# Values stored as word pairs, another start of GpSimd, and other counts of second masks and signs in a graph attention kernel

**Profile.** One profiled execution on the slowest core, in us unless ns is written; L12 is line 12 of the kernel. 1 busy time (PEld: TensorE's weight loads), 2 busy tenths in 40 slices (PEclk: granted clock), 3 DMA queues, 4 the chain that ended last, 5 costly groups with the idle time before them and its releaser, 6 DMA issues.

```text
span 990.1 us, 25032 instructions
## 1 busy us (share of the span) xinstructions
PE 868.1 (88%) x10064; PEld 777.6 (79%) x10064; DVE 728.5 (74%) x1052; ACT 596.1 (60%) x464; POOL 156.9 (16%) x91
## 2 busy tenths in 40 slices
PE   2898489888898888988889895889898899999997
PEld 1787489888898888988889885567677678787875
DVE  6543798999999999999999995374763765464643
ACT  1567899888988889788898870265442421212120
POOL 4000111122201222022220213031111000000000
PEclk9899689999999999999999998798877999999999
DMA  7476111011110111101111012532011000000001
GB/s 298 141 247 244 55 44 45 4 44 46 44 45 3 44 46 44 45 3 44 46 44 45 3 45 60 191 128 75 32 33 43 1 1 25 18 21 21 12 32 43
DMA packets 20106, 59.56 MB, mean 60 GB/s; under 512 B 2946, under 2 KB 5602, under 8 KB 16163
## 3 DMA queue, kind: packets, MB, share of 16 engines
q1 hardware_dynamic: 20002, 57.98, 16.5%
HBM read 49.45 MB, written 4.33 MB: 54 GB/s over the span
## 4 chain that ended last, share of the span: by engine, by line
PE 73%; DVE 12%; issue 7%; ACT 4%; DMA 2%; DVEq 1%; ACTq 0%; SPq 0%
PE bank L1379 12%; PE bank L1380 12%; PE bank L1538 9%; PE bank L1551 9%; PE bank L1384 8%; DVE masks L956 5%; PE bank L1387 4%; PE bank L1412 4%; PE bank L1446 3%; PE bank L1322 3%; ACT signs L667 3%; PE bank L1520 2%; PE bank L1456 2%; DVE sums L968 1%; PE bank L1327 1%
## 5 line engine op out<-in xcount | busy, mean ns | idle before, releaser
L667 ACT ACTIVATE signs<-s_bc,s 128x2048 int8<-128x2048 f32 x224 | 427.6, 1989 | 60.6 <-DVE masks L956 57.4
L1379 PE MATMUL bank<-vals,masks 128*128 128x99 bf16 x2560 | 255.5, 210 | 58.4 <-DVE sums L968 42.9
L1379 PEld LDWEIGHTS bank<-vals,masks 128*128 128x128 fp8e4 x2560 | 240.1, 100 | 65.6 <-issue 61.1
L1380 PE MATMUL bank<-vals,masks 128*128 128x99 bf16 x2560 | 255.6, 212 | 0.0
L1380 PEld LDWEIGHTS bank<-vals,masks 128*128 128x128 fp8e4 x2560 | 240.8, 98 | 0.0
L1384 PE MATMUL bank<-vals,masks 128*128 128x198 bf16 x1536 | 206.9, 249 | 0.0
L1387 PE MATMUL bank<-vals,edges 128*128 128x99 bf16 x1536 | 204.8, 206 | 0.0
L956 DVE TENSOR_TENSOR masks<-edges,signs 128x1024 int32<-128x1024 int32 x128 | 180.5, 1420 | 13.7 <-DVE signs L950 4.7
L1387 PEld LDWEIGHTS bank<-vals,edges 128*128 128x128 fp8e4 x1536 | 149.0, 97 | 0.0
L1384 PEld LDWEIGHTS bank<-vals,masks 128*128 128x128 fp8e4 x1536 | 147.9, 96 | 0.3
L797 ACT ACTIVATE h_full<-bank 128x512 f32<-128x512 f32 x64 | 38.3, 598 | 139.3 <-PE bank L1538 134.5
(11 more groups left out here) (192 smaller groups left out, 1269.0 us busy)
## 6 DMA issues: line engine op xcount, KB each, us to landing
adj_stage<-in_adj_dram SPq DMA_DIRECT2D x16, 1024.0 KB, 4.9
s_bc<-s_rows SPq DMA_DIRECT2D x14, 1024.0 KB, 4.9
rows<-in_x_dram SPq DMA_DIRECT2D x4, 1024.0 KB, 11.9
x<-in_x_dram SPq DMA_DIRECT2D x4, 1024.0 KB, 6.2
hq<-rows SPq DMA_DIRECT2D x16, 256.0 KB, 3.1
out_dram<-out_rows SPq DMA_DIRECT2D x16, 256.0 KB, 2.0
stage<-in_L_ffn_Win_dram SPq DMA_DIRECT2D x5, 512.0 KB, 3.5
stage<-in_L_ffn_Wout_dram SPq DMA_DIRECT2D x5, 512.0 KB, 3.4
```

The lines of the kernel that those rows point to most:

```text
L667: nc.scalar.activation(signs[:, j % SIGNS, :], s1_bc[i][:], ACT.Sign, bias=s12[:, j, bass.ds(H + h, 1)]).then_inc(signs_act, 1)
L1379: mm(below, neg, flat_slot(vals[i], 2 * j), start=first, stop=last, skip_group_check=True)
L1380: m = mm(above, masks[:, j % RING, 1, n].bitcast(F8), flat_slot(vals[i], 2 * j + 1), start=False, stop=last, skip_group_check=True)
```

**Timings so far.**

| what | value |
|---|---|
| time, median of 3 runs | 994.52 us (993.08 to 994.99) |
| the profiled execution's own time | 991.98 us |
| its span | 990.1 us |
| busy over the span: PE, DVE, ACT, POOL | 868.1, 728.5, 596.1, 156.9 us |
| signs by ScalarE (L667), 224 | 427.6 us, 1989 ns each |
| masks by AND (L956), 128 | 180.5 us, 1420 ns each |
| masks by XOR (L960), 80 | 110.5 us, 1381 ns each |
| emptying reductions (L968), 128 | 62.6 us |
| signs by VectorE (L950) | 1283 ns each |
| matmuls of 99 columns (L1379, L1380), 2560 each | 255.5 and 255.6 us |
| GpSimd's operations of a head (L550, L553, L522) | 2430, 1845 and 2908 ns |
| adjacency copies by ScalarE in the setup (L637) | 1.90 us each |

**Reference program.**

```python
# N = 2048 nodes, D_IN = 512, H = 16 heads, DH = 32
seq = (x @ W_seq).reshape(N, H, DH)
score1 = jnp.einsum('nhd,d->hn', seq, a1)
score2 = jnp.einsum('nhd,d->hn', seq, a2)
scores = score1[:, :, None] + score2[:, None, :]
scores = jax.nn.leaky_relu(scores, negative_slope=ALPHA)      # ALPHA = 0.2
scores = scores + (1.0 - adj)[None, :, :] * MASK_VAL
attn = jax.nn.softmax(scores, axis=-1)
hidden = jnp.einsum('hij,jhd->ihd', attn, seq).reshape(N, D_IN)
```

**Change tried.** The two bf16 upper parts of a value and its fp32 form now lie in one pair of 32-bit words: the weighted value is written into word 0 of the pair, whose upper half is the first part; the difference to it goes to word 1, whose upper half is the second part; the third part overwrites the lower half of word 0. The matmuls read three of the four halves. The buffers for the weighted values and for the residue are gone. The negation of the edge groups' weights is done once in the setup, and the full adjacency of these tiles is stored once more with the factor -120. GpSimd starts to combine when VectorE has cut the group before the emptying, and no longer with the first bank of the last group. Edge groups are now 3 and 7 (4 tiles) and no longer 1, 4 and 7 (6 tiles). VectorE makes the signs of tiles 3, 8 and 13, one group ahead of their use, where it made those of tiles 1 and 10.

```diff
-    SIGN_ON_DVE = (1, 10)
+    SIGN_ON_DVE = (3, 8, 13)
-    EDGE_FIRST, EDGE_STEP = 1, 3
+    EDGE_FIRST, EDGE_STEP = 3, 4
-    SLOTS = 2 * T + N_EDGE
-        vals = [place(f"vals{i}", [P, SLOTS, PART, DV], BF16) for i in range(2)]
-        weighted = place("weighted", [P, T, 2, DV])
-        residue = place("residue", [P, T, 2, DV])
+        vals = [place(f"vals{i}", [P, T, 2, DV, 2]) for i in range(2)]
+        minus_edges = place("minus_edges", [P, N_EDGE, N], I8)
...
+        def part(words, which):
+            return words.bitcast(BF16)[..., (1, 3, 2)[which]]
...
-            def last_group_started(h):
-                pool.wait_ge(bank_passed, BANKS * (GROUPS_FREE + NG * h + NG - 1) + 1)
-            def weigh_ahead(h):
-                pool.wait_ge(vals_ready, h)
-                weigh(nc.gpsimd, h)
+            def emptying_starts(h):
+                pool.wait_ge(pos_cut, N_POS * (h + 1) + up_to(pos_groups, GROUPS_AHEAD - 1))
+            def weigh_ahead(h, i):
+                pool.wait_ge(bank_passed, BANKS * (GROUPS_FREE + NG * (h - 1)))
+                weigh(nc.gpsimd, h, i)
...
             with pool.Fori(0, H // 2 - 2) as hp:
                 for i in range(2):
-                    last_group_started(2 * hp + i + 1)
+                    emptying_starts(2 * hp + i + 1)
                     combine(2 * hp + i, i)
-                    weigh_ahead(2 * hp + i + 3)
+                    weigh_ahead(2 * hp + i + 3, 1 - i)
...
+                if 2 * tp + i in edge_tiles:
+                    nc.scalar.activation(minus_edges[:, edge_tiles.index(2 * tp + i), :], adj_stage[:, i, :],
+                                         ACT.Copy, scale=MINUS_EDGE).then_inc(minus_ready, 1)
...
-                nc.vector.tensor_copy(v[:, :, 0, :], w).then_inc(dve_step, 1)
-                nc.vector.tensor_tensor(r, w, v[:, :, 0, :], ALU.subtract).then_inc(dve_step, 1)
-                nc.vector.tensor_copy(v[:, :, 1, :], r).then_inc(dve_step, 1)
-                nc.vector.tensor_tensor(v[:, :, 2, :], r, v[:, :, 1, :], ALU.subtract).then_inc(dve_step, 1)
-                nc.vector.tensor_scalar(minus, over_zero, -1.0, None, ALU.mult).then_inc(vals_ready, 1)
+                nc.vector.tensor_tensor(rest, words, part(vals[i], 0), ALU.subtract).then_inc(dve_step, 1)
+                nc.vector.tensor_tensor(part(vals[i], 2), rest, part(vals[i], 1), ALU.subtract).then_inc(vals_ready, 1)
...
+                if g + 1 < NG:
+                    cut_signs(h, i, g + 1)
...
-                        psum[b][:, 0:2 * Q_PER_BANK * SIDE].rearrange("p (g a d) -> p g d a", a=PART, d=DV),
+                        psum[b][:, 0:2 * Q_PER_BANK * SIDE].rearrange("p (g d a) -> p g d a", a=PART, d=DV),
...
+            def side(i, j, s):
+                return vals[i][:, j, s].bitcast(BF16)[:, :, 1:4]
...
-                                mm(below, neg, flat_slot(vals[i], 2 * j), start=first, stop=last, skip_group_check=True)
+                                mm(below, neg, side(i, j, 0), start=first, stop=last, skip_group_check=True)
...
-                                m = mm(above, edges[:, j, n].bitcast(F8), flat_slot(vals[i], 2 * j + 1), start=False, stop=last,
+                                m = mm(above, minus_edges[:, edge_tiles.index(j), n].bitcast(F8), side(i, j, 1), start=False,
```

More of the change, by code:

```diff
@@ L46, in gat_ffn @@
     EDGE = 8.0
+    MINUS_EDGE = -120.0
     DV = DH + 1
@@ L122, in gat_ffn @@
         s1_bc = [place(f"s1_bc{i}", [P, N]) for i in range(2)]
-        vals = [place(f"vals{i}", [P, SLOTS, PART, DV], BF16) for i in range(2)]
-        weighted = place("weighted", [P, T, 2, DV])
-        residue = place("residue", [P, T, 2, DV])
+        vals = [place(f"vals{i}", [P, T, 2, DV, 2]) for i in range(2)]
+        SMALL_AT = at[0]
         sums = [place(f"sums{i}", [P, T, 2, DV]) for i in range(2)]
@@ L129, in gat_ffn @@
         rden = place("rden", [P, T])
+        SMALL_END = at[0]
         scale_n = [place(f"scale_n{i}", [P, T, 2]) for i in range(2)]
-        SMALL_AT = at[0]
+        minus_edges = place("minus_edges", [P, N_EDGE, N], I8)
         SIGNS_AT = SETUP_AT
@@ L138, in gat_ffn @@
         VALS_AT = S1_AT + 2 * 4 * N
-        WEIGHTED_AT = VALS_AT + 2 * -(-2 * SLOTS * SIDE // 32) * 32
         w_seq_sb = place("w_seq_sb", [P, KD, D], F32, SIGNS_AT)
@@ L142, in gat_ffn @@
         adj_stage = place("adj_stage", [P, 2, N], F32, MASKS_AT)
+        w_seq_hi = place("w_seq_hi", [P, KD, D], F32R, MASKS_AT + 2 * 4 * N)
+        w_seq_lo = place("w_seq_lo", [P, KD, D], F32R, MASKS_AT + 2 * 4 * N + 4 * KD * D)
         wa_prod = place("wa_prod", [P, 2, KD, D], F32, S1_AT)
@@ L147, in gat_ffn @@
         xn_lo = [place(f"xn_lo{i}", [P, KD, P], F32R) for i in range(2)]
[L148 to L151, removed]
+        assert at[0] <= SMALL_AT
         at[0] = SMALL_AT
@@ L161, in gat_ffn @@
         shifted = place("shifted", [P, 3, T, H])
+        assert at[0] <= SMALL_END
         HALF = KR * CT
@@ L314, in gat_ffn @@
         edges_ready = sem("edges_ready")
+        minus_ready = sem("minus_ready")
         smax_ready = sem("smax_ready")
@@ L318, in gat_ffn @@
         weights_ready = sem("weights_ready")
+        weights_turned = sem("weights_turned")
         signs_act = sem("signs_act")
@@ L417, in _ @@
             load_x(3)
-            with sp.Fori(1, T // 2) as tp:
+            for tp in range(1, T // 2):
                 for i in range(2):
                     sp.wait_ge(edges_ready, 2 * tp + i - 1)
+                    if 2 * tp + i - 2 in edge_tiles:
+                        sp.wait_ge(minus_ready, up_to(edge_tiles, 2 * tp + i - 2))
                     sp.sem_inc(sp_passed_waits)
-                    sp.dma_start(adj_stage[:, i, :], adj_view[bass.ds(2 * tp + i, 1)].rearrange("a p n -> (a p) n"))\
+                    sp.dma_start(adj_stage[:, i, :], adj_view[2 * tp + i])\
                         .then_inc(adj_in[i], 16)
@@ L517, in gat_ffn, with weigh @@
         ENT_ROOT_AT = 4
-        def weigh(engine, h):
+        def part(words, which):
+            return words.bitcast(BF16)[..., (1, 3, 2)[which]]
+        def weigh(engine, h, i):
             wt = weight[:, :, bass.ds(h, 1), :].rearrange("p t a s -> p t (a s)")
             engine.tensor_tensor(
-                weighted[:, :, :, 0:DH], seq[:, :, bass.ds(DH * h, DH)].unsqueeze(2).to_broadcast([P, T, 2, DH]),
+                vals[i][:, :, :, 0:DH, 0], seq[:, :, bass.ds(DH * h, DH)].unsqueeze(2).to_broadcast([P, T, 2, DH]),
                 wt.unsqueeze(3).to_broadcast([P, T, 2, DH]), ALU.mult).then_inc(weighted_ready, 1)
-            engine.tensor_copy(weighted[:, :, :, DH], wt).then_inc(weighted_ready, 1)
+            engine.tensor_copy(vals[i][:, :, :, DH, 0], wt).then_inc(weighted_ready, 1)
         @block.gpsimd
@@ L559, in lo_piece @@
                     .then_inc(w_lo_ready, 1)
-            def last_group_started(h):
-                pool.wait_ge(bank_passed, BANKS * (GROUPS_FREE + NG * h + NG - 1) + 1)
-            def weigh_ahead(h):
-                pool.wait_ge(vals_ready, h)
-                weigh(nc.gpsimd, h)
+            def emptying_starts(h):
[3 more added lines that the diff above has]
+                weigh(nc.gpsimd, h, i)
             pool.wait_ge(weights_ready, 4)
+            pool.wait_ge(weights_turned, 1)
             pool.wait_ge(seq_ready, 2 + T)
-            weigh_ahead(1)
-            last_group_started(0)
-            weigh_ahead(2)
+            pool.wait_ge(vals_ready, 1)
+            weigh(nc.gpsimd, 1, 1)
+            weigh_ahead(2, 0)
             with pool.Fori(0, H // 2 - 2) as hp:
                 for i in range(2):
-                    last_group_started(2 * hp + i + 1)
+                    emptying_starts(2 * hp + i + 1)
                     combine(2 * hp + i, i)
-                    weigh_ahead(2 * hp + i + 3)
+                    weigh_ahead(2 * hp + i + 3, 1 - i)
             for h in range(H - 4, H - 1):
-                last_group_started(h + 1)
+                if h + 2 < H:
+                    emptying_starts(h + 1)
                 combine(h, h % 2)
                 if h + 3 < H:
-                    weigh_ahead(h + 3)
+                    weigh_ahead(h + 3, 1 - h % 2)
             for n in range(W_OUT_PIECES):
@@ L652, in _ @@
                     deviation(q + 1)
-                with act.Fori(q * TPC // 2, (q + 1) * TPC // 2 - (q == C - 1)) as tp:
+                for tp in range(q * TPC // 2, (q + 1) * TPC // 2 - (q == C - 1)):
                     for i in range(2):
@@ L920, in _, with cut_signs @@
             SPLIT_AT = 6
-            SPLIT, SCALE = 4, 3
+            SPLIT, SCALE = 1, 3
             def split_values(h, i, base):
-                v = vals[i][:, 0:2 * T]
-                w = weighted[:].rearrange("p t s d -> p (t s) d")
-                r = residue[:].rearrange("p t s d -> p (t s) d")
+                words, rest = vals[i][..., 0], vals[i][..., 1]
                 dve.wait_ge(weighted_ready, 2 * (h + 1))
```

(40 more changed lines are left out.)

**Outcome.** The edit cost 5.6% of the run time.

The changed kernel takes 1050.33 us (median of 4 runs, 1046.74 to 1051.61) against 993.8 us before: a ratio of 1.0565, with a 95% interval of 1.0532 to 1.0598. It was forecast at 978 us and is 57 us slower. Its profiled span is 1049.1 us, against 990.1.

The account below looks back on a forecast made before the run. VectorE was taken to bound the attention heads: 1.2 + 1.3 - 1.9 - 0.4 - 2.4 + 1.1 - 0.2 = -1.3 us each, -19.5 us over 15 periods, setup about 3 us more; forecast 978 us, 80% between 969 and 987.

Parts of the forecast that it names:

- The step that failed: Attention stage: TensorE does not bound it, idling 42.9 us at head boundaries; VectorE's work per head is the sum.
- the strongest one to the other side: Attention matmuls reading three words of four: 60 ns instead of 45, TensorE 33.5 us per head, kernel about 1038 us.
- all ways to a slower kernel together: Whole kernel: the chance that the change makes it slower, put at 0.09.
- 1.3 us less in each of 15 periods: Attention heads: the sum of VectorE's added, removed and moved work and waits, -1.3 us per head, -19.5 us over 15 periods.
- setup and first head: Setup: grows by about 3 us, as ScalarE gets four copies of 1.9 us, two of them ahead of the exponentials.
- The split: VectorE per head: two casts and the negation removed, 0.70, 0.71 and 0.47 us, 1.9 us in all.
- the negation: VectorE per head: one of three operations removed, 0.47 us.
- GpSimd's later start: Attention head: GpSimd starts with the reductions, not the last group, so 2.4 us lost in VectorE's masks and xor go.
- overlap the next masks: Attention head: about 2.4 us of GpSimd's 7.4 us run beside VectorE's next masks, an estimated 1.1 us lost.
- The second mask and the third sign: VectorE per head: a second mask for one more pair of tiles adds 1.2 us, a third sign 1.3 us.

**Why the prediction was wrong.**

**The main cause.** The new layout makes the matmuls read each value as three adjacent bf16 out of every four. A step between two matmuls of 99 columns then takes 58.1 ns instead of 45.5, and TensorE, which had stood idle at the head boundaries, bounds the attention. With the values adjacent again, and GpSimd's start, the masks and the signs left as changed, the kernel took 979.35 us instead of 1050.33. With the gapped read put alone into the kernel before, it took 1076.82 us instead of 993.16. So the layout costs 71 us in the changed kernel, more than the whole loss of 57 us; the other parts together gain about 14 us.

**The step that failed** is the one that TensorE does not bound the stage and keeps its 45 ns between matmuls, so that VectorE's work alone was summed. It was true of the rows of the kernel before, but the operand's pattern was part of what the change altered. The prediction did name this way as the strongest one to the other side, with 60 ns for a matmul, 33.5 us per head and 1038 us, and gave all ways to a slower kernel together a chance of 0.09. Measured were 58.1 ns, and 33.29 us for a head that TensorE fills, so that estimate had the mechanism and nearly the size; what was wrong was to leave it out of the sum. No row of the kernel before shows what such a read costs, so a bound, and not the old duration, should have stood in the sum.

**Why 1050 and not 1038.** Every second head is longer than the 33.29 us, seven of them by 25 us in all. TensorE stands still for 2.5 to 2.8 us when its loop of two heads starts again, 18.4 us in all. In the kernel before, this pause lay inside the wait for VectorE's reductions (42.9 us in 15 waits) and cost next to nothing: behind it the first matmul started 0.9 to 1.2 us after the first reduction, against 0.7 us at the other heads. Once TensorE is the bound, it is paid in full. Falls of the clock make most of the rest: two heads with that pause took 36.12 us at a granted clock of 1.00 and 36.96 at a mean of 0.95. In the second the clock was at 1.2 GHz instead of 2.4 for 3.4 us, from 1 us behind the pause on. The other way work the step, shorter than the 60 ns assumed, and the part behind the last emptying, 5.5 us shorter than before.

**The cost goes with the number of short runs, and it is there at 2.4 GHz alone.** Spread over the same 132 bf16 in three runs of 33, the 99 columns took 45.8 ns and the kernel 994.15 us. In 33 runs of three that start eight apart, with a span twice as long, they took 59.0 ns and the kernel 1053.75 us. Per run of three that is (58.1 - 45.5) / 33 = 0.38 ns more, against 45.5 / 99 = 0.46 ns for an adjacent column.

It would be wrong to read this as nearly one more column for each run. The traces also have stretches at a granted clock of 0.50, that is 1.2 GHz. With adjacent values, in the kernel before (timeline, then windows):

```profile
395.56 0.29 PE L1379 MATMUL bank<-vals,masks 128*128 128x99 bf16 x1
...
397.56 0.29 PE L1379 MATMUL bank<-vals,masks 128*128 128x99 bf16 x1
```

```profile
395.56:397.56 2.00, 2.00 (x28) 2.00 (x26) 1.76 (x7) 0.76 (x1) 0.00 (x0) 0.50 0.00 0
```

With runs of three, in the changed kernel:

```profile
396.57 0.27 PE L1387 MATMUL bank<-vals,masks 128*128 128x99 bf16 x1
...
399.57 0.27 PE L1387 MATMUL bank<-vals,masks 128*128 128x99 bf16 x1
```

```profile
396.57:399.57 3.00, 3.00 (x39) 3.00 (x37) 2.42 (x2) 0.36 (x1) 0.00 (x0) 0.50 0.00 0
```

That is 24 steps in 2.00 us and 36 in 3.00 us, 83.3 ns each in both. At 1.2 GHz the gapped read costs nothing. If each run took one more column, the step there would be 83.3 x 132 / 99 = 111 ns, by an estimate. So the cost is not added to the columns. The numbers fit a read that goes on beside them and takes about 58 ns for 33 runs, 1.8 ns a run, at either clock: it shows only where the columns take less. This is a reading of two clock levels and two lengths of run; no run here isolates the read.

The Trainium skill (Advanced Engine Details and Errata, section SBUF Cachelines) says that accesses to the same 16-byte line run at full performance, and that at least two hits on a line are needed to absorb the latency. Both gapped patterns have three bf16 or more on each line that they read from. If that is enough, the step should have stayed at 45 ns; the traces have 58 and 59 at 2.4 GHz, and the measurement decides.

**The other terms.** The kernel with adjacent values took 979.35 us, beside a forecast of 978, but this is not the sum coming true. The forecast was 1.3 us less in each of 15 periods. Its first 14 periods are 0.7 us shorter each than before (426.55 against 436.00 us for all), and part of that is five heads of the kernel before that ran 0.5 to 1.4 us long at a granted clock of 0.91 to 0.95: an undisturbed head is only 0.4 us shorter (30.34 against 30.78). Its last period is 4.0 us longer (29.32 against 25.27), so that all 15 gain 5.4 us where 19.5 were forecast. Its setup and first head grew by 1.2 us (145.01 against 143.78), where 3 were forecast. And its last part is 7.5 us shorter (377.52 against 385.05), which wasn't forecast either. That the total comes within 2 us of the forecast is luck. The terms:

- The split was to save 1.9 us of VectorE's time per head. The first of the two operations takes 1.25 us, but the second, which writes 16-bit halves of 32-bit words 8 bytes apart, takes 2.54 us, twice the 1.26 us of the like one with adjacent output. 3.8 us instead of 4.5 is a saving of about 0.7. Whether the gapped write or the overlap of its input and output doubles it wasn't tried. The kernel with adjacent values saves only the negation, 0.5 us; with that in the place of 1.9 the forecast sum for a head is 0.1 us more than before, and an undisturbed head took 0.4 us less. This half microsecond is spread over several terms and was not followed up.
- GpSimd's later start gained what was forecast, in part by luck. Before, two masks took 4.07 us and an XOR 2.00 beside it. Now the masks take 1.2 us each and the eight reductions stay at 3.90. The forecast let 2.4 us of GpSimd's work overlap the next masks, at a loss of 1.1 us. But GpSimd's own four operations shrink from about 7.4 to 5.2 us, and no mask is slowed; the loss that is left is one small operation of 1.23 us instead of 0.21, 1.0 us. By the Trainium skill (SBUF — State Buffer, section Who interferes with whom) VectorE and GpSimd share one pair of ports, and only that pair contends; the trace agrees, with 3.90 us for the reductions out of PSUM beside GpSimd and 1.23 us for the small operation that reads SBUF: it starts at 360.78 us, and GpSimd's operation of 1.93 us beside it runs from 360.04 to 361.97.
- The second mask and the third sign cost what was forecast, 1.2 and 1.3 us.
- The end was not forecast. GpSimd combines the last head but one, and cuts the next stage's weights, ahead of the last emptying now, where it did so beside and behind it. This costs in the last period: with adjacent values VectorE's two masks of 1.2 us took 4.97 together there, the next mask 3.26, a sign 3.38 instead of 1.28 and a mask 2.28, and TensorE waited 2.8 us for a mask. GpSimd was at work there from 576.5 to 590.2 us.

```profile
577.55 4.97 DVE L969 TENSOR_TENSOR masks<-edges,signs 128x1024 int32<-128x1024 int32 x2
582.55 3.26 DVE L973 TENSOR_TENSOR masks<-edges,masks 128x1024 int32<-128x1024 int32 x1
585.74 3.38 DVE L954 TENSOR_SCALAR signs<-s_bc,neg_s 128x2048 int8<-128x2048 f32 x1
```

- It gains more behind it, 7.5 us against the 4.0 us that the last period grew. In the same kernel VectorE's last operations take 0.21, 0.19 and 1.23 us where they took 1.21, 1.75 and 2.22, and the first transposes of the next stage start 10.0 us after the last emptying began, not 17.7.

**What to carry to other kernels.**

A layout that saves another engine's copies is also the read pattern of every matmul behind it: count the adjacent runs of the moving operand before counting the copies. Here 33 runs of three bf16 made a matmul of 99 columns 28% slower, three runs of 33 nothing measurable. There are 6,144 such matmuls and 1,024 pairs of 198 and 99 columns, and their loss outweighed by far the 0.7 us of VectorE saved in each head. TensorE had 2.9 us of slack in a head of 30.8 us: once its instructions grow by more than a tenth it is the bound, and then its hidden pauses and falls of its clock are paid as well. And a total near the forecast proves no term of it: here a gain at the end stood in for one that did not come in the heads.

**What the runs showed of the hardware that was not expected.**

- At 2.4 GHz a matmul of 99 columns is slower when its moving operand comes in many short runs: 45.5 ns adjacent, 45.8 in three runs of 33, 58.1 in 33 runs of three four apart, 59.0 in 33 runs of three eight apart.
- At 1.2 GHz the same matmul takes 83.3 ns with adjacent values and 83.3 ns in 33 runs of three.
- A VectorE subtraction of 1056 elements with bf16 output took 1.26 us into adjacent bf16 and 2.54 us into every fourth one, in place. The subtraction of the same size that reads and writes fp32 words 8 bytes apart took 1.25 us, so gapped 32-bit words cost nothing here.
- TensorE paused for about 2.6 us at the start of each pass of a loop of 1024 matmuls, with nothing to wait for that the profile shows. It cost 18.4 us in seven passes where TensorE was the bound, and next to nothing in the kernel before. What it is was not tried.
